# Edge layer 3 of a four-layer graph network: the destination rows added to the source rows by the transfer that gathers them

## The chip, the cores and the metric

The program runs on one core of a Trainium2 chip. The metric is device time in microseconds (us). TensorE is called PE below, VectorE DVE, ScalarE ACT, GpSimd POOL and SyncE SP, as the profile calls them. ACTq, SPq and POOLq are the DMA queues that these engines issue to.

## The reference

A graph has 50,000 nodes with 160 numbers each (64 scalars and 32 vectors of three components) and 50,000 edges, sorted by their destination node. Four layers follow each other; each ends with a residual sum and a layer norm. The change lies in the fourth, layer 3, an attention layer over edges:

```python
s_n, v_n = _equiv_layernorm(s, v, gamma_s, beta_s, gamma_v)
msg_s = (s_n @ Ws_src)[src] + (s_n @ Ws_dst)[dst]
msg_v = (v_n . Wv_src)[src] + (v_n . Wv_dst)[dst]          # einsum over channels
w1 = rbf @ W_rbf
m1_s, m1_v = _cg_tp(msg_s, msg_v, y0, y1, w1 ...)           # first tensor product, with weights per edge
a = leaky(m1_s @ W_alpha) . alpha_dot                       # four heads
alpha = segment softmax of a over dst
val = sigmoid and gates of (m1 @ W_val)
m2 = _cg_tp(val, y0, y1, w2 ...)                            # second tensor product
out = node + (segment_sum(alpha * (m2 @ W_vlin), dst)) @ Wp
```

`msg` is the part that the change touches: for every edge, a row of 160 numbers looked up by the source node, plus a row looked up by the destination node.

## The kernel before

The layers alternate between node passes and edge passes. A pass over nodes before layer 3 writes two tables to HBM: `table_a`, the mapped rows to be looked up by source, and `table_c`, those to be looked up by destination. `edges_layer3` then walks over the edges in T = 98 steps of 512 (SUB = 4 tiles of P = 128 edges, an edge to a partition). It goes from the last edge to the first and hands partial sums down from step to step. All numbers are fp32.

Each engine has its own stream of instructions, written out by `rolled` (L71): it is given a list of stages `(f, lag)`, and in round s it issues, in the order of the list, `f(s - lag)` for each. A stage with a third number runs for that many more rounds. The first rounds and the last ones are written out; the others are a loop of two rounds a turn (its `period`; four on SP and POOL). Engines wait for each other with semaphores alone (`reach` waits until a count is there), and an engine that waits at one instruction does nothing that stands behind it. In layer 3 the lists are, in the order of issue in round s:

| engine | stages of round s, in order |
|---|---|
| SP | load the indices of step s, edge features of s-1, masks of s-3, destinations of s-4, store sums of s-7 |
| POOL | `gather(s)`: four row gathers from `table_a`, four from `table_c` |
| PE | `turn_top(s-4)`, `heads_and_sums(s-4)`, `turn_logits(s-3)`, `weights(s-1)`, `logits_values(s-2)` |
| ACT | `exponentials(s-4)`, `take_second(s-4)`, `take_first(s-2)`, `gate(s-2)` |
| DVE | `make_sel(s-4)`, `subtract_top(s-4)`, `softmax_values(s-3)`, `weigh(s-4)`, `maxima(s-3)`, `hand_down(s-4)`, `first_product(s-1)` |

The stages around the change, with the names and lines that stand in the rows:

- `gather` (L373, its transfers at L381) fetches by index, one transfer for each tile and table, into `rows_in[k][p]` (`e_g`), two buffers for each table. It waits until `rows` says that step t-2 has been read.
- `first_product` (L1911) on DVE adds the two gathered tiles into one tile `rows`: columns 64 to 127 a second time into columns 160 to 223 (L1914, 128x256), then all 160 columns (L1915, 128x640). The copied columns are there so that the cross product can read three neighbouring components from any start. Then `tp1.emit` (L547) forms the first tensor product from `rows` and the edge weights `w` in PSUM (`wh_ps`), and raises `messages`.
- `weights(t)` (L1759) on PE makes `w` in `wh_ps`. That tile also holds the head rows of an older step, so it waits until `weigh` (L1973 to L1984) has read those and raised `weighted`.
- `logits_values(t)` (L1768, L1784 to L1786) on PE waits for `messages` of step t, transposes them, and maps them to logits and values. ACT moves each transposed tile out of PSUM (`take_first`, L1849), and `gate` (L1875 to L1879) reads the results; the last of its five instructions raises `values_taken`.
- `heads_and_sums(t)` (L1768, L1792, L1794, L1801) on PE waits for `messages` of step t+3, the step that `first_product` finished one round before, and for `messages2` of step t. Its head rows go to `wh_ps`, where `weigh` reads them.
- `hand_down` (L1994) on DVE stands ahead of `first_product`, and `make_sel` (L409) of the next round behind it.

A case of the same copy exists in layer 0: there ACT repeats the 64 columns of a gathered tile at L723.

Of the kernel before, what the change touches and what calls it, by code (L numbers as in the profile page):

```python
# [21 lines left out]
ALU = mybir.AluOpType  # L22
# [33 lines left out]
def reach_gate(eng, sem, count, gate):  # L56

    if isinstance(count, int) and count <= 0:
        return
    eng.wait_ge(sem, count)  # L60
    eng.sem_inc(gate, 1)
# [269 lines left out]
class EdgeCommon:  # L331


    def __init__(self, pr, ctx, sig, tables, sums, rows_read, row_width=D, banks=2, chained=False):
# [5 lines left out]

        for n in ("gathered0", "gathered1", "joined"):
            sig[n] = pr.lasting.enter_context(nc.semaphore(f"{pr.name}_{n}"))
            sig.kept.append(n)
        sb = lambda name, shape, dt=F32: ctx.enter_context(nc.sbuf_tensor(f"{pr.name}_{name}", shape, dt))
        self.gather_idx = [sb(f"e_gidx{p}", [P, 3 * SUB], I32) for p in range(4)]
        self.rows_in = [[sb(f"e_g{k}_{p}", [P, SUB, row_width]) for p in range(2)] for k in range(len(tables))]
        self.drow = [sb(f"e_drow{p}", [P, STEP + 2], I32) for p in range(2)]
# [25 lines left out]
    def gather(self, pool, t, p4):  # L373

        sig, p = self.sig, p4 % 2

        reach_gate(pool, sig[self.rows_read], t - 1, sig["pool_gate"])
        reach_gate(pool, sig[f"index_loaded{p4}"], dma_count(t, p4, 16, 4), sig["pool_gate"])
        for j in reversed(range(SUB)):
            for k, (table, slot) in enumerate(self.tables):  # L380
                pool.indirect_dma_start(  # L381
                    out=self.rows_in[k][p][:, j, 0:D], out_offset=None, in_=table,
                    in_offset=bass.IndirectOffsetOnAxis(ap=self.gather_idx[p4][:, slot * SUB + j:slot * SUB + j + 1], axis=0),
                ).then_inc(sig[f"gathered{p}"], 16)
# [1265 lines left out]
def edges_layer3(pr):  # L1650
# [8 lines left out]
    with ExitStack() as ctx:  # L1659
# [4 lines left out]
        width = D + HEADS  # L1664
        ec = EdgeCommon(pr, ctx, sig, [(pr.table_a, 0), (pr.table_c, 2)], pr.sums[3], "rows", banks=1, chained=True)
        tp1 = TensorProduct(pr, ctx, sig, True, "tp1")
        tp2 = TensorProduct(pr, ctx, sig, True, "tp2")
        feat = two("feat", [P, STEP])
        rows = sb("rows", [P, SUB, D + 2 * NV])
        rows2 = sb("rows2", [P, SUB, D + 2 * NV])  # L1670
# [61 lines left out]
        def _(pool):  # L1732
# [7 lines left out]
            for p in range(2):  # L1740
                pool.memset(feat[p][:, :], 0.0).then_inc(sig["msg_zeroed"], 1)
                pool.memset(handed[p][:, :], 0.0).then_inc(sig["msg_zeroed"], 1)
            rolled(pool, T, [(lambda t, p: ec.gather(pool, t, p), 0)], 4)

# [99 lines left out]
        def _(act):  # L1844
# [26 lines left out]
            def gate(t, p):  # L1871
# [7 lines left out]
                act.activation(values[p][:, :, NS:P], tail_ps[:, :, :], ACT.Copy).then_inc(sig["values_taken"], 1)  # L1879

            act.wait_ge(sig["out_zeroed"], 4)
            rolled(act, T, [(exponentials, 4), (take_second, 4, 1), (take_first, 2), (gate, 2)])

        @block.vector
        def _(dve):
# [25 lines left out]
            def first_product(t, p):  # L1911
                a, b = ec.rows_in[0][p], ec.rows_in[1][p]
                ec.gathered(dve, t, p)
                dve.tensor_tensor(rows[:, :, D:D + 2 * NV], a[:, :, NS:NS + 2 * NV], b[:, :, NS:NS + 2 * NV], ALU.add)  # L1914
                dve.tensor_tensor(rows[:, :, 0:D], a[:, :, :], b[:, :, :], ALU.add).then_inc(sig["rows"], 1)  # L1915
                reach(dve, sig["rows"], t + 1)
                reach(dve, sig["w"], t + 1)

                reach(dve, sig["mapped"], tiles_before_first(t - 2) + SUB)
                tp1.emit(dve, t, p, rows, wh_ps, "messages")  # L1920

# [64 lines left out]
            def hand_down(t, p):  # L1986
# [5 lines left out]
                for c, per_head in [(0, 16)] + [(NS + NV * i, 8) for i in range(3)] + [(D, 1)]:  # L1992
# [5 lines left out]

            rolled(dve, T, [(lambda t, p: ec.make_sel(dve, t, p), 4), (subtract_top, 4), (softmax_values, 3),
                            (weigh, 4), (maxima, 3), (hand_down, 4), (first_product, 1)])  # L2000

# [120 lines left out]
```

## Time and profile before

| what | value |
|---|---|
| median of 3 runs | 7539.46 us (7527.52 to 7551.96) |
| the profiled execution | 7544.61 us |
| its span, first to last instruction | 7542.8 us |
| mean granted PE clock | 0.828 of full speed |
| busy over the span | PE 74%, DVE 71%, ACT 50%, POOL 53% |
| layer 3, edge pass | from about 5000 to 6908 us of the span |

The page gives the busy share of each engine over the whole span, and that is a mean over ten passes with different limits. For the change only the layer 3 edge pass matters, so it is read in stretches of time: a window gives each engine's busy time and the PE clock granted in it, and a timeline gives the instructions of an engine in order of time, with the idle time ahead of each and what ended it. An instruction's length in a timeline holds its latency, and the next one often starts before it ends; so lengths in a row add up to more than the time that they take, and starts are what is to be subtracted.

### The profile page before, as it was taken

Reading aid. Unit: us, or ns where it says so; the run is one execution under the profiler, and the core shown is the slowest. Engines: PE = TensorE matmul, PEld = TensorE weight load, DVE = VectorE, ACT = ScalarE, POOL = GpSimd, SP = SyncE. Lnnn points to the kernel's source line nnn. Section 1 sums busy time; section 2 is a strip of 40 time slices with the busy share of each in tenths; the row PEclk is TensorE's granted clock in tenths of the full one; section 3 lists DMA queues with packets and bytes.
Section 4 is the critical chain, followed back from the end, with each engine's and each line's share of the span. In section 5 each row is a group of like instructions: output and inputs, shape, how many; then the busy total and the mean of one; then the engine's idle time right before and its main releaser. Section 6 shows DMA issues by size and latency. Waiting matters only on the chain. (4 is left out here: it accounts for less than half of the span.)

```text
span 7542.8 us, 148009 instructions
## 1 busy us (share of the span) xinstructions
PE 5546.8 (74%) x35088; PEld 5052.1 (67%) x35088; DVE 5334.5 (71%) x19238; ACT 3737.7 (50%) x9415; POOL 3997.5 (53%) x4011
## 2 busy tenths in 40 slices
PE   3449999544588777777999466658888888887777
PEld 3337888444488667776888455557777777776776
DVE  1117888699777644544777566659999999996666
ACT  0004555588655456665555599943333333333444
POOL 6765555576566554444556455544444444443665
PEclk6559999755699989999999788878888888887665
DMA  6764455588655455554555577732222222222555
GB/s 127 119 114 128 140 141 142 154 234 232 181 163 161 130 144 151 149 152 123 150 148 150 142 221 223 222 102 66 68 68 68 69 69 66 68 68 75 162 161 153
DMA packets 811668, 1019.31 MB, mean 135 GB/s; under 512 B 232759, under 2 KB 517048, under 8 KB 811470
## 3 DMA queue, kind: packets, MB, share of 16 engines
q1 hardware_dynamic: 614062, 688.53, 32.2%
q0 software_dynamic: 183424, 297.90, 16.7%
q10 hardware_dynamic: 14112, 32.12, 1.4%
q8 instruction: 23, 0.38, 0.0%
q14 instruction: 47, 0.39, 0.0%
HBM read 623.47 MB, written 394.59 MB: 135 GB/s over the span
## 5 line engine op out<-in xcount | busy, mean ns | idle before, releaser
L494 POOL DMA_INDIRECT n_s_rows<-sums,n_s_idx x1568 | 1566.0, 999 | 1159.4 <-DMA n_s_idx<-first 750.2
L381 POOL DMA_INDIRECT l_e_g<-table_a,l_e_gidx x1176 | 1211.3, 1030 | 1511.0 <-DVE l_rows L1915 585.1
L1849 ACT ACTIVATE l_turned<-l_turn_ps 128x384 f32<-128x384 f32 x784 | 371.3, 490 | 932.7 <-PE l_turn_ps L1768 926.2
L429 ACT ACTIVATE l_e_out<-l_e_sums 128x192 f32<-128x192 f32 (+3 forms) x1568 | 488.1, 311 | 331.9 <-PE l_e_sums L421 137.8
L681 PEld LDWEIGHTS l_m_ps<-l_w,l_turned 128*128 128x128 f32 x3920 | 521.5, 191 | 57.8 <-ACT l_turned L729 55.1
L681 PE MATMUL l_m_ps<-l_w,l_turned 128*128 128x96 f32 (+2 forms) x3920 | 553.3, 272 | 5.6
L1768 PE MATMUL l_turn_ps<-ident,l_tp_msg 128*128 128x128 f32 x2352 | 433.6, 310 | 133.5 <-DVE l_tp_msg L547 111.9
L729 ACT ACTIVATE l_turned<-l_turn_ps 128x384 f32<-128x384 f32 (+1 forms) x784 | 321.7, 435 | 408.4 <-PE l_turn_ps L674 408.3
L381 POOL DMA_INDIRECT l_e_g<-table_x,l_e_gidx x392 | 389.6, 994 | 190.2 <-issue 110.9
L1101 PE MATMUL n_acc_a<-n_w,n_xa 128*128 128x160 f32 x784 | 227.8, 467 | 331.2 <-DMA n_xb<-in_xT_narrow 326.9
L381 POOL DMA_INDIRECT l_e_g<-table_c,l_e_gidx x392 | 400.3, 1021 | 129.4 <-issue 129.4
L210 POOL DMA_INDIRECT first<-first_rows,first_idx x392 | 381.1, 972 | 146.2 <-issue 134.7
L1768 PEld LDWEIGHTS l_turn_ps<-ident,l_tp_msg 128*128 128x128 f32 x2352 | 330.0, 173 | 172.1 <-issue 155.8
L1101 PEld LDWEIGHTS n_acc_a<-n_w,n_xa 128*128 128x128 f32 x784 | 192.7, 311 | 356.4 <-issue 356.4
L261 PE MATMUL p_acc_a<-p_w,p_xa 128*128 128x128 f32 x784 | 197.4, 432 | 317.3 <-DMA p_xb<-in_xT_narrow 308.0
L1759 PE MATMUL l_wh_ps<-l_w,l_feat 128*128 128x224 f32 x784 | 253.8, 488 | 208.6 <-DVE l_weighted L1984 194.2
L261 PEld LDWEIGHTS p_acc_a<-p_w,p_xa 128*128 128x128 f32 x784 | 172.9, 325 | 340.6 <-issue 340.5
L689 PE MATMUL l_e_sums<-l_mapped,l_e_sel 128*128 128x192 f32 (+1 forms) x1568 | 390.9, 331 | 5.9 <-DVE l_mapped L775 3.5
L311 DVE TENSOR_TENSOR p_h<-p_acc_a,attr 128x512 f32<-128x512 f32 x98 | 67.8, 692 | 444.0 <-PE p_acc_b L262 294.9
L1039 PE MATMUL n_f<-n_w,n_x_turn_wide 128*128 128x192 f32 x784 | 229.1, 377 | 199.2 <-ACT n_f L1245 151.5
L1039 PE MATMUL n_f<-n_w,n_turn_wide 128*128 128x192 f32 x784 | 268.0, 433 | 130.1 <-ACT n_turn_last L1033 130.1
L1759 PEld LDWEIGHTS l_wh_ps<-l_w,l_feat 128*128 128x128 f32 x784 | 194.2, 259 | 246.6 <-issue 233.3
(264 smaller groups left out, 18188.7 us busy)
## 6 DMA issues: line engine op xcount, KB each, us to landing
l_e_drow<-in_dst_rows SPq DMA_DIRECT2D x392, 257.0 KB, 3.7
table_x<-n_x SPq DMA_DIRECT2D x196, 320.0 KB
n_x<-table_x SPq DMA_DIRECT2D x196, 320.0 KB, 4.1
table_a<-n_f SPq DMA_DIRECT2D x196, 320.0 KB
sums<-l_e_out SPq DMA_DIRECT2D x98, 384.0 KB, 4.5
sums<-l_e_out SPq DMA_DIRECT2D x98, 328.0 KB
sums<-l_e_out SPq DMA_DIRECT2D x98, 324.0 KB, 4.2
table_a<-p_h ACTq DMA_DIRECT2D x98, 320.0 KB
```

The source lines that it names most:

```text
L210: pool.indirect_dma_start(out=pr.first, out_offset=bass.IndirectOffsetOnAxis(ap=first_idx[p][:, k:k + 1], axis=0), in_=first_rows[p][:, k: ...
L261: pe.matmul(acc_a[p][:, j, :], xa[p][:, j * P:(j + 1) * P], w[:, 0:P], start=True, stop=True)
L381: pool.indirect_dma_start(out=self.rows_in[k][p][:, j, 0:D], out_offset=None, in_=table, in_offset=bass.IndirectOffsetOnAxis(ap=self.gathe ...
L429: act.activation(self.out[p][:, j, 0:self.width], self.o_ps[k % 2][:, 0:self.width], ACT.Copy).then_inc(self.sig["out_ready"], 1)
L494: pool.indirect_dma_start(out=self.rows[p][:, j, :], out_offset=None, in_=self.sums, in_offset=bass.IndirectOffsetOnAxis(ap=self.idx[p][:, ...
L681: mm = pe.matmul(m_ps[:, j, cuts[q]:cuts[q + 1]], turned[k % 2][:, q * P:(q + 1) * P], w[:, c_m + cuts[q]:c_m + cuts[q + 1]], start=True, ...
L689: pe.matmul(ec.o_ps[k % 2][:, 0:width], ec.sel[p][:, j, :], mapped[p][:, j, :], start=True, stop=True).then_inc(sig["summed"], 1)
L1039: pe.matmul(rows[:, :, 0:96], self.wide[:, j, :], weights[:, :, 0:96], start=True, stop=True)
L1101: pe.matmul(acc_a[p][:, j, 0:D], xa[p][:, j * P:(j + 1) * P], w[:, 0:D], start=True, stop=True)
L1759: mm = pe.matmul(wh_ps[:, j, 0:224], feat[p][:, j * P:(j + 1) * P], w[:, c_rbf:c_rbf + 224], start=True, stop=True)
L1768: mm = pe.transpose(turn_ps[k % 2][:, q * P:(q + 1) * P], msg[:, j, q * P:(q + 1) * P], pr.ident[:, :])
L1849: act.activation(turned[k % 2][:, :], turn_ps[k % 2][:, 0:3 * P], ACT.Copy).then_inc(sig["turn_taken"], 1)
```

## The change

The source rows are gathered as before. The destination rows are gathered by a second transfer (`gather_add`) that adds what it reads onto the source rows in SBUF. It is issued by POOL one round later, after a wait for the source rows' landing, and raises `added`. The two DVE additions and the tile `rows` go; the tensor product reads the gathered tile itself, which is now 224 columns wide. The 64 repeated columns are written by a new ACT stage, `copies`, after `added`; DVE waits for it (`rows_doubled`). There are four buffers for gathered rows in place of two times two, so steps are counted modulo four there, and the loops of ACT and DVE have four rounds a turn, as POOL's and SP's had already. The gather now waits for `messages` in place of `rows`.

```diff
@@ -338,12 +338,13 @@
         self.sums, self.width = sums
         width = self.width
 
-        for n in ("gathered0", "gathered1", "joined"):
+        depth = self.depth = 4 if chained else 2
+        for n in [f"gathered{p}" for p in range(depth)] + ["joined"]:
             sig[n] = pr.lasting.enter_context(nc.semaphore(f"{pr.name}_{n}"))
             sig.kept.append(n)
         sb = lambda name, shape, dt=F32: ctx.enter_context(nc.sbuf_tensor(f"{pr.name}_{name}", shape, dt))
         self.gather_idx = [sb(f"e_gidx{p}", [P, 3 * SUB], I32) for p in range(4)]
-        self.rows_in = [[sb(f"e_g{k}_{p}", [P, SUB, row_width]) for p in range(2)] for k in range(len(tables))]
+        self.rows_in = [[sb(f"e_g{k}_{p}", [P, SUB, row_width]) for p in range(depth)] for k in range(len(tables))]
         self.drow = [sb(f"e_drow{p}", [P, STEP + 2], I32) for p in range(2)]
         self.sel = [sb(f"e_sel{p}", [P, SUB, P]) for p in range(2)]
         self.out = [sb(f"e_out{p}", [P, SUB, width]) for p in range(2)]
@@ -372,9 +373,9 @@
 
     def gather(self, pool, t, p4):
 
-        sig, p = self.sig, p4 % 2
-
-        reach_gate(pool, sig[self.rows_read], t - 1, sig["pool_gate"])
+        sig, p = self.sig, p4 % self.depth
+
+        reach_gate(pool, sig[self.rows_read], t - self.depth + 1, sig["pool_gate"])
         reach_gate(pool, sig[f"index_loaded{p4}"], dma_count(t, p4, 16, 4), sig["pool_gate"])
         for j in reversed(range(SUB)):
             for k, (table, slot) in enumerate(self.tables):
@@ -1662,11 +1663,13 @@
         ps = lambda n, shape: ctx.enter_context(nc.psum_tensor(f"l3_{n}", shape, F32))
         two = lambda n, shape: [sb(f"{n}{p}", shape) for p in range(2)]
         width = D + HEADS
-        ec = EdgeCommon(pr, ctx, sig, [(pr.table_a, 0), (pr.table_c, 2)], pr.sums[3], "rows", banks=1, chained=True)
+        ec = EdgeCommon(pr, ctx, sig, [(pr.table_a, 0)], pr.sums[3], "messages", D + 2 * NV, banks=1, chained=True)
         tp1 = TensorProduct(pr, ctx, sig, True, "tp1")
         tp2 = TensorProduct(pr, ctx, sig, True, "tp2")
         feat = two("feat", [P, STEP])
-        rows = sb("rows", [P, SUB, D + 2 * NV])
+        for p in range(4):
+            sig[f"added{p}"] = pr.lasting.enter_context(nc.semaphore(f"l3_added{p}"))
+            sig.kept.append(f"added{p}")
         rows2 = sb("rows2", [P, SUB, D + 2 * NV])
         turned = [sb(f"turned{k}", [P, 3 * P]) for k in range(2)]
         leak, relu, logits = two("leak", [P, SUB, NS]), two("relu", [P, SUB, NS]), two("logits", [P, SUB, HEADS])
@@ -1740,7 +1743,18 @@
             for p in range(2):
                 pool.memset(feat[p][:, :], 0.0).then_inc(sig["msg_zeroed"], 1)
                 pool.memset(handed[p][:, :], 0.0).then_inc(sig["msg_zeroed"], 1)
-            rolled(pool, T, [(lambda t, p: ec.gather(pool, t, p), 0)], 4)
+
+            def gather_add(t, p):
+
+                reach_gate(pool, sig[f"gathered{p}"], dma_count(t, p, 16 * SUB, 4), sig["pool_gate"])
+                for j in reversed(range(SUB)):
+                    pool.indirect_dma_start(
+                        out=ec.rows_in[0][p][:, j, 0:D], out_offset=None, in_=pr.table_c,
+                        in_offset=bass.IndirectOffsetOnAxis(ap=ec.gather_idx[p][:, 2 * SUB + j:2 * SUB + j + 1], axis=0),
+                        compute_op=ALU.add,
+                    ).then_inc(sig[f"added{p}"], 16)
+
+            rolled(pool, T, [(lambda t, p: ec.gather(pool, t, p), 0), (gather_add, 1)], 4)
 
         @block.tensor
         def _(pe):
@@ -1878,8 +1892,16 @@
                 act.activation(values[p][:, :, 0:NS], a_ps[:, :, D:D + NS], ACT.Copy)
                 act.activation(values[p][:, :, NS:P], tail_ps[:, :, :], ACT.Copy).then_inc(sig["values_taken"], 1)
 
+            def copies(t, p):
+
+                rows = ec.rows_in[0][p]
+                reach(act, sig[f"added{p}"], dma_count(t, p, 16 * SUB, 4))
+                act.activation(rows[:, :, D:D + 2 * NV], rows[:, :, NS:NS + 2 * NV], ACT.Copy).then_inc(sig["rows_doubled"], 1)
+
             act.wait_ge(sig["out_zeroed"], 4)
-            rolled(act, T, [(exponentials, 4), (take_second, 4, 1), (take_first, 2), (gate, 2)])
+            by_two = lambda f: lambda t, p: f(t, p % 2)
+            rolled(act, T, [(by_two(exponentials), 4), (by_two(take_second), 4, 1), (by_two(take_first), 2), (by_two(gate), 2),
+                            (copies, 1)], 4)
 
         @block.vector
         def _(dve):
@@ -1909,15 +1931,12 @@
                                   ALU.subtract).then_inc(sig["below"], 1)
 
             def first_product(t, p):
-                a, b = ec.rows_in[0][p], ec.rows_in[1][p]
-                ec.gathered(dve, t, p)
-                dve.tensor_tensor(rows[:, :, D:D + 2 * NV], a[:, :, NS:NS + 2 * NV], b[:, :, NS:NS + 2 * NV], ALU.add)
-                dve.tensor_tensor(rows[:, :, 0:D], a[:, :, :], b[:, :, :], ALU.add).then_inc(sig["rows"], 1)
-                reach(dve, sig["rows"], t + 1)
+                reach(dve, sig[f"added{p}"], dma_count(t, p, 16 * SUB, 4))
+                reach(dve, sig["rows_doubled"], t + 1)
                 reach(dve, sig["w"], t + 1)
 
                 reach(dve, sig["mapped"], tiles_before_first(t - 2) + SUB)
-                tp1.emit(dve, t, p, rows, wh_ps, "messages")
+                tp1.emit(dve, t, p % 2, ec.rows_in[0][p], wh_ps, "messages")
 
             def softmax_values(t, p):
                 reach(dve, sig["relu"], t + 1)
@@ -1996,8 +2015,9 @@
                                             f.to_broadcast([1, HEADS, per_head]), ALU.mult)
                 ins.then_inc(sig["handed"], 1)
 
-            rolled(dve, T, [(lambda t, p: ec.make_sel(dve, t, p), 4), (subtract_top, 4), (softmax_values, 3),
-                            (weigh, 4), (maxima, 3), (hand_down, 4), (first_product, 1)])
+            by_two = lambda f: lambda t, p: f(t, p % 2)
+            rolled(dve, T, [(by_two(lambda t, p: ec.make_sel(dve, t, p)), 4), (by_two(subtract_top), 4), (by_two(softmax_values), 3),
+                            (by_two(weigh), 4), (by_two(maxima), 3), (by_two(hand_down), 4), (first_product, 1)], 4)
 
     finish_pass(nc, sig)
```

What this does to the order on the engines, inside the loop. First ACT, the end of one round and the start of the next, before: `turned` are the moved transposes, `leak` to `values` the five instructions of `gate`, `ex` the first of the next round.

```order
L1849 ACTIVATE l3_turned0<-l3_turn_ps0 128x384
L1849 ACTIVATE l3_turned1<-l3_turn_ps1 128x384
L1875 ACTIVATE l3_leak0<-l3_a_ps 128x256
L1876 ACTIVATE l3_relu0<-l3_a_ps 128x256
L1877 ACTIVATE l3_half_tanh0<-l3_a_ps 128x384
L1878 ACTIVATE l3_values0<-l3_a_ps 128x4x64
L1879 ACTIVATE l3_values0<-l3_e_sums0 128x4x64
L1866 ACTIVATE l3_ex1<-l3_below 128x16
```

And the same place on ACT with the change, where `e_g0_1` is a gathered tile.

```order
L1863 ACTIVATE l3_turned0<-l3_turn_ps0 128x384
L1863 ACTIVATE l3_turned1<-l3_turn_ps1 128x384
L1889 ACTIVATE l3_leak0<-l3_a_ps 128x256
L1890 ACTIVATE l3_relu0<-l3_a_ps 128x256
L1891 ACTIVATE l3_half_tanh0<-l3_a_ps 128x384
L1892 ACTIVATE l3_values0<-l3_a_ps 128x4x64
L1893 ACTIVATE l3_values0<-l3_e_sums0 128x4x64
L53 ISA
L1899 ACTIVATE l3_e_g0_1<-l3_e_g0_1 128x4x64
L1880 ACTIVATE l3_ex1<-l3_below 128x16
```

The copy stands last in its round, behind the whole of `gate`; nothing else on ACT moved.

Then DVE around the start of `first_product`, before: `handed` is `hand_down`, `rows` the two additions, `tp1` the tensor product.

```order
L1994 TENSOR_TENSOR l3_handed0<-l3_e_out1,l3_shrink0 1x4
L53 ISA
L1914 TENSOR_TENSOR l3_rows<-l3_e_g0_1,l3_e_g1_1 128x4x64
L1915 TENSOR_TENSOR l3_rows<-l3_e_g0_1,l3_e_g1_1 128x4x160
L53 REGISTER_ALU
L547 TENSOR_TENSOR l3_tp1_ws<-l3_wh_ps,l3_rows 128x256
L547 TENSOR_TENSOR l3_tp1_msg1<-l3_wh_ps,l3_rows 128x4x64
```

The same place on DVE with the change.

```order
L2013 TENSOR_TENSOR l3_handed0<-l3_e_out1,l3_shrink0 1x4
L53 ISA
L53 REGISTER_ALU
L548 TENSOR_TENSOR l3_tp1_ws<-l3_wh_ps,l3_e_g0_1 128x256
L548 TENSOR_TENSOR l3_tp1_msg1<-l3_wh_ps,l3_e_g0_1 128x4x64
```

The two additions are gone; the product keeps its place, last in the round, and reads the gathered tile.

POOL in the loop with the change (before, a step's eight transfers stood together, source and destination by turns).

```order
L382 DMA l3_e_g0_2<-table_a,l3_e_gidx2 128x160 x4
L60 ISA
L1751 DMA l3_e_g0_1<-table_c,l3_e_gidx1 128x160 x4
L382 DMA l3_e_g0_3<-table_a,l3_e_gidx3 128x160 x4
L1751 DMA l3_e_g0_2<-table_c,l3_e_gidx2 128x160 x4
```

The four adding transfers of a step stand behind the four plain ones of the step after it.

## Rows read from the trace of the kernel before

**Rows 1.** The page, busy time of the engines.

```profile
PE 5546.8 (74%) x35088; PEld 5052.1 (67%) x35088; DVE 5334.5 (71%) x19238; ACT 3737.7 (50%) x9415; POOL 3997.5 (53%) x4011
```

**Rows 2.** Windows: us, then busy us per engine; clock, DMA share.

```profile
6000.00:6500.00 500.00, 403.07 (x2740) 370.82 (x2740) 474.76 (x1358) 179.20 (x498) 223.83 (x209) 0.89 0.24 68
```

**Rows 3.** Tile l_rows: ns minimum/median/maximum, first and last start.

```profile
L1914 DVE TENSOR_TENSOR l_rows<-l_e_g x98: 404/406/470, 5009.5 to 6858.6; 128x256 f32<-128x256 f32 x98
L1915 DVE TENSOR_TENSOR l_rows<-l_e_g x98: 804/805/819, 5009.9 to 6858.9; 128x640 f32<-128x640 f32 x98
```

**Rows 4.** Timeline of DVE: start us, length us, instruction, idle before it.

```profile
6000.65 0.28 DVE L547 TENSOR_TENSOR l_tp_msg<-l_wh_ps,l_tp_dot 128x128 f32<-128x128 f32 x1
...
6008.30 0.55 DVE L1973 TENSOR_TENSOR l_e_h<-l_wh_ps,edge 128x384 f32<-128x384 f32 x1
...
6010.29 0.17 DVE L1984 COPY l_weighted<-l_ex 128x16 f32<-128x16 f32 x1
...
6013.04 0.58 DVE L1994 TENSOR_TENSOR l_handed<-l_e_out,l_shrink 1x64 f32<-1x64 f32 x5
...
6014.82 0.42 DVE L547 TENSOR_TENSOR l_tp_ws<-l_wh_ps,l_rows 128x256 f32<-128x256 f32 x1
...
6019.24 0.28 DVE L547 TENSOR_TENSOR l_tp_msg<-l_wh_ps,l_tp_dot 128x128 f32<-128x128 f32 x1
...
6027.71 0.56 DVE L1973 TENSOR_TENSOR l_e_h<-l_wh_ps,edge 128x384 f32<-128x384 f32 x1 [0.91 <-PE l_wh_ps L1794]
```

**Rows 5.** Timeline of PE, the same columns.

```profile
5015.58 3.32 PE L1759 MATMUL l_wh_ps<-l_w,l_feat 128*128 128x224 f32 x8 [13.28 <-DVE l_tp_msg L547]
...
5992.11 3.07 PE L1759 MATMUL l_wh_ps<-l_w,l_feat 128*128 128x224 f32 x8 [1.92 <-DVE l_weighted L1984]
...
6010.60 1.75 PE L1759 MATMUL l_wh_ps<-l_w,l_feat 128*128 128x224 f32 x8 [2.15 <-DVE l_weighted L1984]
...
6019.81 1.54 PE L1768 MATMUL l_turn_ps<-ident,l_tp_msg 128*128 128x128 f32 x6 [2.32 <-DVE l_tp_msg L547]
```

**Rows 6.** Timeline of ACT, the same columns.

```profile
5995.93 0.87 ACT L1849 ACTIVATE l_turned<-l_turn_ps 128x384 f32<-128x384 f32 x2 [6.45 <-PE l_turn_ps L1768]
...
6001.47 0.42 ACT L1879 ACTIVATE l_values<-l_e_sums 128x256 f32<-128x256 f32 x1
...
6012.80 0.87 ACT L1849 ACTIVATE l_turned<-l_turn_ps 128x384 f32<-128x384 f32 x2 [5.06 <-PE l_turn_ps L1768]
...
6018.33 0.42 ACT L1879 ACTIVATE l_values<-l_e_sums 128x256 f32<-128x256 f32 x1
```

**Rows 7.** Windows of four short stretches, columns as in rows 2.

```profile
5992.10:5995.20 3.10, 3.09 (x10) 2.74 (x11) 3.03 (x9) 0.00 (x0) 0.00 (x0) 0.55 0.33 116
6010.60:6012.40 1.80, 1.80 (x10) 1.75 (x11) 1.76 (x2) 0.00 (x0) 0.00 (x0) 1.00 0.54 181
6019.80:6023.10 3.30, 3.29 (x15) 3.30 (x16) 3.27 (x13) 1.55 (x5) 2.69 (x3) 0.50 0.26 74
5015.50:5019.50 4.00, 3.92 (x12) 3.56 (x13) 0.00 (x0) 0.00 (x0) 2.93 (x4) 0.50 0.22 61
```

**Rows 8.** Groups by line, 5500 to 6500 us: count, busy us, mean ns.

```profile
L1759 PE MATMUL l_wh_ps<-l_w,l_feat 128*128 128x224 f32 x416 | 132.6, 482 | 106.5 <-DVE l_weighted L1984 106.5
```

**Rows 9.** Line 723, a copy of the same shape in another layer.

```profile
L723 ACT ACTIVATE l_e_g<-l_e_g x98: 402/403/417, 584.7 to 1351.2; 128x256 f32<-128x256 f32 x98
```

**Rows 10.** Groups by line of POOL, whole span.

```profile
L381 POOL DMA_INDIRECT l_e_g<-table_c,l_e_gidx x392 | 400.3, 1021 | 129.4 <-issue 129.4
...
L461 POOL DMA_INDIRECT sums<-l_e_rest,open_rows x12 | 18.4, 1534 | 103.0 <-ACT l_e_rest L455 100.2 <-issue 2.7
```

**Rows 11.** Transfers: median us from issue to landing, last column.

```profile
l_e_gidx<-in_edge_index SPq DMA_DIRECT2D x392, 6.0 KB, 3.5
...
sums<-l_e_rest,open_rows POOLq DMA_INDIRECT x12, 3.3
```

**Rows 12.** Timeline of SP.

```profile
6009.28 0.34 SPq L359 DMA_DIRECT2D l_e_gidx<-in_edge_index  x1
```

## The prediction

> **What bounds the kernel now.** I read the page first: no engine is busy more than 74% of the span [rows 1], but that is a mean over ten passes. A window inside the layer 3 edge pass shows the limit there: DVE is busy 474.76 of 500 us, 95%, PE 403.07 [rows 2]. The groups of the two additions give the pace: they run 98 times, the second one from 5009.9 to 6858.9 us, so a round takes (6858.9 - 5009.9) / 97 = 19.06 us [rows 3]. Then I read the timelines of DVE, PE and ACT side by side over two rounds, to see who hands over to whom. The reader is to see a circle in them, which closes once a round:
>
> - `weigh` ends on DVE (L1984, 6010.29 + 0.17 = 6010.46) [rows 4], and 0.14 us later PE, which had stood idle 2.15 us for it, starts `weights` [rows 5].
> - behind `weights` on PE stands `logits_values`; ACT starts to move its first transposes at 6012.80 and ends `gate` at 6018.33 + 0.42 = 6018.75 [rows 6].
> - meanwhile DVE runs `maxima`, `hand_down` (to 6013.04 + 0.58 = 6013.62), the two additions, and the product from 6014.82 to 6019.24 + 0.28 = 6019.52 [rows 4].
> - the product's end lets PE start `heads_and_sums`, which had idled 2.32 us for it [rows 5], and `weigh` of the next round waits for these head rows: 0.91 us at 6027.71, not at all at 6008.30 [rows 4].
>
> So today the product and the pair `logits_values` and `gate` run side by side, both behind `weigh`. DVE is the fuller of the two, PE is close behind it.
>
> **What the change removes.** Two DVE additions of 406 and 805 ns in each of 98 steps [rows 3]. In the timeline they take 6014.82 - 6013.62 = 1.20 us a round [rows 4]. If nothing else moved, DVE's round would be shorter by this, at most 98 x 1.20 = 118 us in all.
>
> **What it adds.** On ACT a copy of 128x256, which takes 403 ns in another layer [rows 9]. On POOL four adding transfers in place of four plain ones. Plain ones take 1.02 us each plus some 0.33 of idle (129.4 / 392) [rows 10]; nothing in the trace adds into SBUF, so the nearest row is the transfer that adds into HBM, 1.53 us [rows 10]. Bounds for the issue: 0.9 us (a little below plain) to 1.53; I take the adding one. POOL then has 4 x 1.35 + 4 x 1.86 = 12.8 us a round, below 19.06 already. The landing is early too. The index of a step is fetched at 6009.28 and lands 3.5 us later [rows 11, 12]; the adding transfers that stand behind that step's gather are for the step before it, which ACT copies two rounds after this. So they are issued by 6013 + 13 = 6026 and, at 3.3 us a landing [rows 11], done by 6029, against a copy that comes after 6050. I cost the transfers at nothing; their cover is more than 20 us.
>
> **What it moves, and where it decides.** The copy is last in ACT's round, behind `gate`, and the product waits for it. ACT is an in-order engine, so the product of step s-1 can't start before `gate` of step s-2 has ended in the same round. And that gate is behind `logits_values`, `weights` and `weigh` of the same round. The two branches that ran side by side now stand in a row. Nothing is queued behind the waiting product on DVE in its round; but its `messages` start PE's `heads_and_sums`, and those hold `weigh`. The new circle, in us:
>
> - `weigh` end to `weights` start: 0.14 [rows 4, 5].
> - `weights` start to the first move on ACT: 6012.80 - 6010.60 = 2.20 where PE was granted its full 2.4 GHz (1.00), 5995.93 - 5992.11 = 3.82 where it was at about 0.55, mostly 1.2 GHz [rows 5 to 7]. The mean `weights` takes 132.6 / 52 = 2.55 (416 records, 8 a round) [rows 8], between 1.75 and 3.07, so the slow kind has a share of (2.55 - 1.75) / 1.32 = 0.61. I take 2.20 + 0.61 x 1.62 = 3.19. PE's wait ahead of it stays the length of `weigh`, so the share should stay.
> - first move to the end of `gate`: 5.95 (5.96 in the other round) [rows 6].
> - the copy: 0.40 long, but ACT overlaps neighbours, so 0.25 to 0.40 and I take 0.30, plus 0.05 to hand over: 0.35.
> - the product: 6019.52 - 6014.82 = 4.70 [rows 4].
> - product end to the next `weigh`: 7.37 where DVE's own work was the longer (6008.30 - 6000.93), 6027.71 - 6019.52 = 8.19 where PE's heads were [rows 4]. In that second case PE ran at 0.50 for its first 3.3 us [rows 7]. With the change PE stands idle from the end of `logits_values` to the end of the product, about 1.6 for `gate` + 0.35 + 4.70 = 6.6 us in place of 2.32. Behind the nearest longer wait, 13.28 us at 5015.58, the clock stayed at 0.50 for 4.0 us [rows 5, 7]. So I take 8.19 and 0.3 for the longer slow stretch: 8.5. Its ends are 7.37 and, with all of the heads at 1.2 GHz, about 10.
> - `weigh`: 6010.46 - 6008.30 = 2.16 [rows 4].
>
> Sum: 0.14 + 3.19 + 5.95 + 0.35 + 4.70 + 8.50 + 2.16 = 24.99 us a round, 5.93 more than 19.06; the 1.20 of the additions are gone from it already. The pass has 97 such intervals, of which the first two or three are not yet full circles: 95 x 5.93 = 563 us. The fill grows as the first adding transfers stand behind two gathers on POOL: one more set of four, 4 x 1.86 = 7 us, I take 10 with the irregular rounds. The profiled execution took 7544.6 us (7542.8 of span), 5 us over the median of the three runs: 7544.6 + 563 + 10 = 8118, say **8120 us**.
>
> On PE's clock the Trainium skill has a rule that speaks against the change ("TensorE: Matmul & The Clock Gate", section "HAM oscillation — how this bites in real kernels"): a loop that leaves TensorE waiting in every round begins each round throttled to half again. By that rule the 7.37 above can't come about, and the 8.50 stands; without it the round would be 1.13 us shorter, 107 us in all. The trace agrees with it so far: 0.50 behind both the 2.32 and the longer wait [rows 5, 7].
>
> **The rivals.**
>
> 1. *The copy gets through ahead of `gate`, and the change is faster.* ACT does stand idle 5.06 us ahead of 6012.80 [rows 6] and the sum has landed long before. If the copy were done by 6013.62, where DVE is free, the product would start 1.20 us earlier, and the time would be 7545 - 118 = 7427, or nearer 7545 where PE's heads (8.19) hold the round instead. Against it: the copy's place in ACT's order, behind instructions that need `weights` of the same round; and the take ahead of it starts 0.8 us before DVE is free, and ends 5 us after.
> 2. *The circle closes, but PE keeps its full clock.* 0.14 + 2.20 + 5.95 + 0.30 + 4.70 + 7.37 + 2.16 = 22.82; 95 x 3.76 + 5 gives 7907. For it: two of five `weights` are fast today. Against it: the longer wait ahead of the heads.
> 3. *PE is slow throughout, or the adding transfers are.* With 3.82, a copy of 0.45 and heads of 10: 27.2, so 95 x 8.2 + 15 gives 8340. The transfers would decide instead only if POOL's round passed 25 us, (25 - 5.4) / 4 = 4.9 us for each adding transfer in place of 1.53.
>
> **How the numbers follow.** The forecast has 0.84, rival 1 has 0.04 (0.01 of it within 0.3%), rival 2 0.06, rival 3 0.06. Its own range: the share of slow `weights` between 0.3 and 1 moves the round by -0.5 to +0.6, the heads between 7.9 and 9.2 by -0.6 to +0.7, the copy by 0.1; not all at once, so about -1.0 to +1.1 us a round, 8025 to 8225. To hold 8 in 10 with the rivals next to it I reach from 7950 to 8240. The three runs of before spread over 24 us, 0.3%; less than that can't be told from no change. Faster 0.03, within 0.3% 0.01, slower 0.96.
>
> **What would show it.** Right: in the profile after, DVE idle some 5 us in every round ahead of the product's first instruction, released by ACT's copy; the copy right behind the last instruction of `gate`; PE idle 6 to 7 us ahead of `heads_and_sums`, released by the product; DVE's busy share in the pass down from 95% to about 68% (17 of 25 us); a round of 24 to 26 us; POOL's waits off the path. Wrong: a round below 19.06 us, or the product released by `w` or by the transfer and not by the copy; or a round near 25 whose idle time stands elsewhere, at POOL above all.

## The result, and the profile after

The changed kernel takes 8238.51 us (median of 4 runs, 8211.78 to 8247.61) against 7542.14 (4 runs, 7527.52 to 7551.96): 1.0919 times as long, 95% interval 1.0888 to 1.0951. The direction and the circle are those of the forecast; the time is 119 us beyond its 8120.

The pass has slowed as a whole. First the page after, the busy time of PE and DVE over the span, and the queue that carries instructions (packets, MB, share).

```profile
PE 5732.3 (70%) x35088; PEld 5245.2 (64%) x35088; DVE 5233.4 (64%) x19042; ACT 3772.3 (46%) x9513; POOL 4171.2 (51%) x4011
...
q14 instruction: 159, 1.30, 0.1%
```

DVE has 101 us less to do than in [rows 1], PE somewhat more, as its matmuls run at a lower clock. The last line matters later; on the page of before it is:

```profile
q14 instruction: 47, 0.39, 0.0%
```

Next the window that answers to [rows 2] (us, busy us of PE, PEld, DVE, ACT and POOL; PE clock, DMA share, GB/s), and the first instruction of the product with its first and last start.

```profile
6000.00:6500.00 500.00, 325.56 (x1974) 303.22 (x1973) 326.92 (x950) 135.86 (x378) 193.29 (x150) 0.76 0.24 50
...
L548 DVE TENSOR_TENSOR l_tp_ws<-l_wh_ps,l_e_g x98: 423/424/426, 5021.8 to 7560.4; 128x256 f32<-128x256 f32 x98
```

DVE is down from 95% to 65% of the window, the clock from 0.89 to 0.76. A round takes (7560.4 - 5021.8) / 97 = 26.17 us, in place of the 19.06 of [rows 3].

The timelines show where the time stands (start us, length us, instruction, idle before it and what ended it). First DVE, one round and the start of the next product.

```profile
6002.44 0.42 DVE L548 TENSOR_TENSOR l_tp_ws<-l_wh_ps,l_e_g 128x256 f32<-128x256 f32 x1 [6.72 <-ACT l_e_g L1899]
...
6006.86 0.28 DVE L548 TENSOR_TENSOR l_tp_msg<-l_wh_ps,l_tp_dot 128x128 f32<-128x128 f32 x1
...
6015.31 0.56 DVE L1992 TENSOR_TENSOR l_e_h<-l_wh_ps,edge 128x384 f32<-128x384 f32 x1 [0.80 <-PE l_wh_ps L1808]
...
6017.31 0.17 DVE L2003 COPY l_weighted<-l_ex 128x16 f32<-128x16 f32 x1
...
6020.06 0.58 DVE L2013 TENSOR_TENSOR l_handed<-l_e_out,l_shrink 1x64 f32<-1x64 f32 x5
...
6027.87 0.42 DVE L548 TENSOR_TENSOR l_tp_ws<-l_wh_ps,l_e_g 128x256 f32<-128x256 f32 x1 [7.23 <-ACT l_e_g L1899]
```

Then ACT over the end of that round: its first move of transposes, the last instruction of `gate`, the copy.

```profile
6021.50 0.87 ACT L1863 ACTIVATE l_turned<-l_turn_ps 128x384 f32<-128x384 f32 x2 [6.50 <-PE l_turn_ps L1782]
...
6027.03 0.42 ACT L1893 ACTIVATE l_values<-l_e_sums 128x256 f32<-128x256 f32 x1
6027.30 0.45 ACT L1899 ACTIVATE l_e_g<-l_e_g 128x256 f32<-128x256 f32 x1
```

And PE: the heads that wait for the product, and `weights`.

```profile
6007.28 1.54 PE L1782 MATMUL l_turn_ps<-ident,l_tp_msg 128*128 128x128 f32 x6 [6.44 <-DVE l_tp_msg L548]
...
6017.63 3.29 PE L1773 MATMUL l_wh_ps<-l_w,l_feat 128*128 128x224 f32 x8 [1.91 <-DVE l_weighted L2003]
```

The reader is to see one circle in these rows. `weigh` ends at 6017.48, `weights` starts 0.15 later, ACT takes its transposes at 6021.50 and ends `gate` at 6027.45; the copy ends at 6027.75, and the product, for which DVE has been free since 6020.64, starts at 6027.87. The product's end in turn lets PE begin its heads, after 6.44 us of idle where [rows 5] had 2.32.

One round in four is longer. The same rows of DVE 50 us later:

```profile
6058.18 0.28 DVE L548 TENSOR_TENSOR l_tp_msg<-l_wh_ps,l_tp_dot 128x128 f32<-128x128 f32 x1
6061.21 0.87 DVE L410 TENSOR_SCALAR l_e_sel<-l_e_drow,dst_f 128x128 f32<-128x128 int32 x4 [2.75 <-issue]
...
6071.19 0.56 DVE L1992 TENSOR_TENSOR l_e_h<-l_wh_ps,edge 128x384 f32<-128x384 f32 x1 [2.63 <-PE l_wh_ps L1808]
```

Between the last instruction of a product and `make_sel` DVE stands still for 2.75 us, waiting for nothing that the profile names ("issue"), and `weigh` then waits longer for PE. `make_sel` is the first stage of the loop's body, so this is the place where the loop branches back. Counted from `weigh` to `weigh` the rounds go 24.9, 24.9, 26.4, 29.5 us, over and over; over the whole pass there are 22 such stalls, of 2.7 to 3.1 us.

How the stall reaches `weigh` stands in ACT and PE: behind `make_sel` on DVE stands `subtract_top` (`below`), which `exponentials` on ACT waits for; and `take_second`, which moves the heads' transposes, stands behind `exponentials`. ACT's waits for `below` from 6000 to 6500 us (us in total, times, longest), and PE's row of that round:

```profile
ACT l_ex L1880 <- DVE l_below L1929: 123.1, 19, 8.6
```

```profile
6063.17 0.69 PE L1806 MATMUL l_wh_ps<-l_w,l_turned 128*128 128x64 f32 x2 [1.93 <-ACT l_turned L1863]
```

ACT waits 8.5 us or more there in the rounds with a stall and 5.7 to 5.8 in the others, in which PE has no such gap in its heads. The rest of the summary of waits in the same window has the circle and that stall, each with its count in some 19 rounds:

```profile
PE l_turn_ps L1782 <- DVE l_tp_msg L548: 124.2, 19, 6.7
...
DVE l_tp_ws L548 <- ACT l_e_g L1899: 102.4, 15, 7.2
...
DVE l_tp_ws L548 <- issue: 22.4, 4, 5.6
...
DVE l_e_sel L410 <- issue: 8.2, 3, 2.7
...
DVE l_e_sel L410 <- PE l_e_sums L422: 5.6, 2, 2.8
```

The last two lines are the five stalls of the window; why two of them carry PE's name is said with the first experiment.

DVE waits for the copy in 15 rounds; in the four others, the rounds right behind a stall, the profile names nothing for the wait of 5.6, though the copy ends right ahead of the product there too.

### The profile page after: what moved, and what is told of

Same layout as the page of the kernel before. It is cut to its first block and busy times, and to the rows that moved or that the text cites. A ratio compares the mean times of both kernels' runs of the same rounds, so it can differ in the third digit from the quotient of the medians.

```text
span 8241.2 us, 147620 instructions
## 1 busy us (share of the span) xinstructions
PE 5732.3 (70%) x35088; PEld 5245.2 (64%) x35088; DVE 5233.4 (64%) x19042; ACT 3772.3 (46%) x9513; POOL 4171.2 (51%) x4011
## 5 line engine op out<-in xcount | busy, mean ns | idle before, releaser
L382 POOL DMA_INDIRECT l_e_g<-table_a,l_e_gidx x1176 | 1155.0, 982 | 2005.2 <-DMA l_e_gidx<-in_edge_index 1288.8
L1782 PE MATMUL l_turn_ps<-ident,l_tp_msg 128*128 128x128 f32 x2352 | 495.7, 351 | 629.2 <-DVE l_tp_msg L548 602.5
L1782 PEld LDWEIGHTS l_turn_ps<-ident,l_tp_msg 128*128 128x128 f32 x2352 | 391.8, 198 | 653.6 <-issue 638.1
L1751 POOL DMA_INDIRECT l_e_g<-table_c,l_e_gidx x392 | 633.1, 1615 | 119.4 <-issue 119.1
L548 DVE TENSOR_TENSOR l_tp_ws<-l_wh_ps,l_e_g 128x256 f32<-128x256 f32 x98 | 41.6, 424 | 656.7 <-ACT l_e_g L1899 527.0
L410 DVE TENSOR_SCALAR l_e_sel<-l_e_drow,dst_f 128x128 f32<-128x128 int32 x1568 | 342.5, 283 | 63.7 <-PE l_e_sums L422 40.7
```

Source lines behind the costliest of these rows:

```text
L382: pool.indirect_dma_start(out=self.rows_in[k][p][:, j, 0:D], out_offset=None, in_=table, in_offset=bass.IndirectOffsetOnAxis(ap=self.gathe ...
L1751: pool.indirect_dma_start(out=ec.rows_in[0][p][:, j, 0:D], out_offset=None, in_=pr.table_c, in_offset=bass.IndirectOffsetOnAxis(ap=ec.gath ...
L1782: mm = pe.transpose(turn_ps[k % 2][:, q * P:(q + 1) * P], msg[:, j, q * P:(q + 1) * P], pr.ident[:, :])
```

## The experiments

The theory to test has two parts: the loss that was forecast is made by the copy's place behind `gate`, and what lies beyond it by the four-round loops of DVE and ACT, through the stall once a turn. Against it stand that the copy and the adding transfers are dear in themselves, wherever they are put, and that the stall comes from the transfers or the four buffers. Four kernels (the changed one and three new ones) cross the two edits: copy behind or ahead of `gate`, loops of four or of two rounds. The kernel before ran beside them at 7533.25 us (9 runs, 7517.24 to 7556.6) and, beside the later four, at 7534.42 (10 runs, 7507.91 to 7548.0).

**The copy ahead of the takes of `first_product`'s results, loops of four kept.**

```diff
-            rolled(act, T, [(by_two(exponentials), 4), (by_two(take_second), 4, 1), (by_two(take_first), 2), (by_two(gate), 2),
-                            (copies, 1)], 4)
+            rolled(act, T, [(by_two(exponentials), 4), (by_two(take_second), 4, 1), (copies, 1), (by_two(take_first), 2),
+                            (by_two(gate), 2)], 4)
```

> The changed kernel with one thing different: ACT's copy of the 64 columns stands between take_second and take_first, not behind gate. Theory A (the product stands behind gate because the copy does): the wait of 6.5 us a round ahead of the product goes, the round falls from 26.5 us to about 18.2 plus 1 us a round for the longer loop, so 19.2, and the time to about 7560 us (7480 to 7640). Rival B (the adding transfers, or POOL, hold the round): the product still waits, now for the transfer, and the time stays over 8000 us.

Measured: 7504.05 us (7484.38 to 7517.34), 0.9955 of before [0.9934, 0.9975]. The round falls from 26.17 to (6830.0 - 5024.1) / 97 = 18.62 us by the product's first instruction:

```profile
L548 DVE TENSOR_TENSOR l_tp_ws<-l_wh_ps,l_e_g x98: 405/405/426, 5024.1 to 6830.0; 128x256 f32<-128x256 f32 x98
```

Moving one instruction past two stages takes 734 us back, and the changed kernel is then a little faster than before. The gap is smaller than the 118 us that the additions were worth, and its waits name the other part:

```profile
DVE l_e_sel L410 <- PE l_e_sums L422: 18.2, 7, 2.7
DVE l_e_sel L410 <- issue: 16.1, 6, 2.8
```

In 1000 us there are 13 such waits, one for every fourth round of 18.8 us. In some the profile names PE's reading of `e_sel`, which had ended long before; all are as long, so that is only the last event it had.

**Loops of two rounds and two buffers, the copy still behind `gate`.** POOL then has to issue the adding transfers of the step before ahead of the plain ones.

```diff
-        depth = self.depth = 4 if chained else 2
+        depth = self.depth = 2
...
-            rolled(pool, T, [(lambda t, p: ec.gather(pool, t, p), 0), (gather_add, 1)], 4)
+            rolled(pool, T, [(gather_add, 1), (lambda t, p: ec.gather(pool, t, p), 0)], 4)
...
+            rolled(act, T, [(exponentials, 4), (take_second, 4, 1), (take_first, 2), (gate, 2), (copies, 1)])
...
+            rolled(dve, T, [(lambda t, p: ec.make_sel(dve, t, p), 4), (subtract_top, 4), (softmax_values, 3),
+                            (weigh, 4), (maxima, 3), (hand_down, 4), (first_product, 1)])
```

> The changed kernel with two buffers of gathered rows in place of four, so that the loops of DVE and ACT have two rounds a turn as before (POOL issues the adding transfers of a step ahead of the next step's gather); the copy still stands behind gate. Theory A (the once in four rounds 2.75 to 3.08 us that DVE stands behind the product is the loading of instructions for a loop of four rounds): the stall goes, every round is 25.0 to 26.4 us as three of four are now, and the time falls by 90 to 110 us to about 8135 (8100 to 8170). Rival B (the stall is one of data, of the destination rows or PE's sums): it stays, and the time is within 0.5% of 8238.

Measured: 8139.62 us (8128.42 to 8151.92), 1.079 of before [1.0767, 1.0812]. That is 99 us less than the changed kernel, and 20 from the forecast. The queue of instructions, the product and DVE's wait for the copy:

```profile
q14 instruction: 47, 0.39, 0.0%
...
L548 DVE TENSOR_TENSOR l_tp_ws<-l_wh_ps,l_e_g x98: 423/424/426, 5024.6 to 7478.8; 128x256 f32<-128x256 f32 x98
...
DVE l_tp_ws L548 <- ACT l_e_g L1900: 248.0, 36, 7.2
```

The stalls at `make_sel` are gone, and with them 112 instruction packets; the wait for the copy is as before this edit. The round is 25.30 us.

**Both edits.** The copy between `take_second` and `take_first`, in the kernel just shown.

```diff
-            rolled(act, T, [(exponentials, 4), (take_second, 4, 1), (take_first, 2), (gate, 2), (copies, 1)])
+            rolled(act, T, [(exponentials, 4), (take_second, 4, 1), (copies, 1), (take_first, 2), (gate, 2)])
```

> Both at once: two rounds a turn, and the copy between take_second and take_first. If the two costs are all that the change brings, the gain of the additions is left: 1.15 us a round on DVE, less what PE's heads take back. About 7460 us (7420 to 7520), faster than before. Rival (the adding transfer has a cost of its own, as POOL now has 13 us of issue a round with two buffers): 7545 or more.

Measured: 7428.03 us (7422.29 to 7447.84), 0.9848 of before [0.9828, 0.9868]. This version beats both kernels. Window of 1000 us, columns as above, the product, and DVE's largest wait:

```profile
5500.00:6500.00 1000.00, 813.08 (x5822) 744.57 (x5820) 955.31 (x2771) 390.54 (x1108) 686.85 (x442) 0.93 0.34 72
...
L548 DVE TENSOR_TENSOR l_tp_ws<-l_wh_ps,l_e_g x98: 404/405/426, 5025.0 to 6765.2; 128x256 f32<-128x256 f32 x98
...
DVE l_e_h L1991 <- PE l_wh_ps L1809: 28.6, 34, 2.2
```

DVE is busy 955 of 1000 us again, the product waits for no copy, and a round takes 17.94 us: 1.12 less than before, against the 1.20 that the additions took in [rows 4]. So the four cases give: copy behind `gate` 711.6 us with loops of two (8139.62 - 7428.03) and 734 with loops of four; the longer loops 99 and 76 us; the additions and all that replaced them -105 (7428.03 - 7533.25).

**The kernel before with loops of four rounds on DVE and ACT.** Nothing else: no adding transfer, no copy, no four buffers. ACT's list is wrapped in the same way as DVE's here.

```diff
-            rolled(dve, T, [(lambda t, p: ec.make_sel(dve, t, p), 4), (subtract_top, 4), (softmax_values, 3),
-                            (weigh, 4), (maxima, 3), (hand_down, 4), (first_product, 1)])
+            by_two = lambda f: lambda t, p: f(t, p % 2)
+            rolled(dve, T, [(by_two(lambda t, p: ec.make_sel(dve, t, p)), 4), (by_two(subtract_top), 4), (by_two(softmax_values), 3),
+                            (by_two(weigh), 4), (by_two(maxima), 3), (by_two(hand_down), 4), (by_two(first_product), 1)], 4)
```

> The kernel before, with nothing of the change but the loops of DVE and ACT written with four rounds a turn in place of two. Theory A (a loop of four rounds has its instructions loaded again in every turn, and DVE stands still for it): 23 turns at 3 to 4 us each, 70 to 95 us slower, about 7630 (7600 to 7650), with DVE idle for some 3 us behind the product once in four rounds. Rival B (the stall belongs to the adding transfers): no change, 7520 to 7565.

Measured: 7636.37 us (7627.82 to 7643.32), 1.0125 of before [1.0103, 1.0147], so 103 us for the same instructions in a longer loop.

```profile
q14 instruction: 158, 1.29, 0.1%
...
DVE l_e_sel L409 <- PE l_e_sums L421: 24.4, 9, 2.8
```

Packets and stalls are those of the changed kernel. The adding transfers and the buffers are cleared of the stall.

**Which of the two loops.** The kernel with both edits, with a loop of four on ACT alone, and on DVE alone (the same lines as above, on one engine).

> The kernel with both changes (e3_both), but ACT's loop of layer 3 written with four rounds a turn, DVE's with two. Theory A (the loading that stalls is that of DVE's loop, 257 rows of instructions against ACT's 133): no difference, 7410 to 7450 us, and no stall behind the product. Rival B (it is ACT's loop): about 7500.

> The kernel with both changes (e3_both), but DVE's loop of layer 3 written with four rounds a turn, ACT's with two. Theory A (DVE's loop is the one that is loaded again in every turn): about 7505 us (7485 to 7530), with DVE idle 2.5 to 3 us behind the product once in four rounds. Rival B (ACT's loop): 7410 to 7450.

Measured: on ACT 7433.81 us (7418.86 to 7439.01), 0.9859 of before [0.9843, 0.9876], against 0.9848 without: no difference that can be told. On DVE 7504.83 (7495.17 to 7525.29), 0.9966 [0.995, 0.9982]: 77 us dearer, and equal to the first experiment, which has both loops at four and four buffers too. The queue on ACT's and then on DVE's version, and DVE's stalls in the second:

```profile
q14 instruction: 48, 0.39, 0.0%
```

```profile
q14 instruction: 158, 1.29, 0.1%
...
DVE l_e_sel L410 <- PE l_e_sums L422: 24.1, 9, 2.8
DVE l_e_sel L410 <- issue: 10.7, 4, 2.8
```

So it is DVE's loop alone. Counted in the traces, with the waits and register steps, a turn of DVE's loop is 304 instructions in the changed kernel and 165 before; of ACT's 177 and 87.

**PE kept busy while it waits.** In the two-round kernel with the copy behind `gate`, 28 matmuls whose result nobody reads are put in PE's idle time ahead of the heads.

```diff
                 reach_gate(pe, sig["fall"], t + 1, sig["pe_gate"])
+                for _ in range(28):
+                    pe.matmul(small_ps[:, 0:P], pr.ident[:, :], pr.ident[:, :], start=True, stop=True)
```

> The kernel with loops of two rounds and the copy behind gate (e2_two_rounds), and 28 more matmuls of 128 columns on PE in every round, ahead of the transposes of turn_top, into columns of PSUM that those transposes or later ones overwrite: work without use, in the 6 to 7 us that PE stands idle for the product. Theory A (part of the loss is PE's clock behind that idle time): the heads start at 2.4 GHz, the time from the product's end to weigh falls from 8.56 to about 7.4 us, where DVE's own work ends, the round from 25.5 to 24.3, the time from 8140 to about 8025 (7990 to 8060). Rival B (the heads take this long at either clock): 8120 to 8160.

Measured: 8016.75 us (7999.31 to 8020.24), 1.0629 of before [1.0611, 1.0647]; 123 us faster for work that does nothing. First the window of the kernel without the filler, then, of the one with it, the window and the filler and first heads in PE's timeline:

```profile
5500.00:6500.00 1000.00, 656.21 (x4146) 610.88 (x4145) 684.86 (x1969) 284.69 (x788) 420.16 (x317) 0.78 0.25 51
```

```profile
5500.00:6500.00 1000.00, 871.52 (x6710) 812.82 (x6709) 715.17 (x2075) 292.10 (x831) 438.66 (x331) 0.95 0.26 54
...
6013.15 6.47 PE L1853 MATMUL l_small_ps<-ident 128*128 128x128 f32 x56
6020.12 0.96 PE L1783 MATMUL l_turn_ps<-ident,l_tp_msg 128*128 128x128 f32 x6
```

The granted clock rises from 0.78 to 0.95, and the first transposes of the heads take 0.96 us in place of the 1.54 in the timeline of after. The stretch from the product's end to the next `weigh` is 7.45 us with the filler and 8.56 without. Some 480 us of the loss against before remain, with DVE still waiting for the copy in every round.

**A destination transfer that overwrites.** The fastest version without `compute_op=ALU.add`, so the source rows are lost: the sum of the two lookups is left out, and only the cost of adding is read from it.

> The kernel with both changes (e3_both), but the transfer of the destination rows writes plainly over the source rows and adds nothing, so the messages are those of the destination rows alone. It prices the adding itself. Theory A (the adding is hidden behind DVE and PE): the time stays at 7428 (7410 to 7450), while POOL's time for one such transfer falls from 1.6 to about 1.0 us. Rival B (with two buffers the adding transfers hold some rounds): 7400 or less.

Measured: 7410.94 us (7396.9 to 7416.38), 0.9835 of before [0.9819, 0.9852], against 0.9848 [0.9828, 0.9868] with adding. The intervals overlap, and the difference of the medians is 17 us, from two jobs; but every run here is below every run with adding (the lowest of those 7422.29, and 7418.86 in ACT's version with four rounds). So adding seems to have a small price, some 20 us at most; two jobs do not settle it. On POOL the difference is plain (count, busy us and mean ns, idle before), with adding and then without:

```profile
L1752 POOL DMA_INDIRECT l_e_g<-table_c,l_e_gidx x222 | 450.5, 2029 | 199.1 <-DMA l_e_g<-table_a,l_e_gidx 148.5 <-issue 50.6
```

```profile
L1752 POOL DMA_INDIRECT l_e_g<-table_c,l_e_gidx x224 | 254.7, 1137 | 208.2 <-DMA l_e_g<-table_a,l_e_gidx 157.0 <-issue 51.2
```

An adding transfer keeps POOL 2.03 us, where the expectation had 1.6, an overwriting one 1.14. With adding POOL is busy 687 of the 1000 us in the window above, so there is room on POOL for the difference.

## Why the prediction came out as it did

The terms of the forecast's circle, as means over the rounds of the pass (worked out from the timelines, us):

| term | predicted | changed kernel | loops of two | loops of two, PE filled |
|---|---|---|---|---|
| `weigh` end to `weights` | 0.14 | 0.15 | 0.15 | 0.15 |
| `weights` to the first move on ACT | 3.19 | 3.06 | 3.44 | 3.13 |
| first move to `gate`'s end | 5.95 | 6.15 | 6.01 | 5.98 |
| copy and hand-over | 0.35 | 0.39 | 0.40 | 0.40 |
| product | 4.70 | 4.70 | 4.70 | 4.70 |
| product's end to the next `weigh` | 8.50 | 9.88 | 8.56 | 7.45 |
| `weigh` | 2.16 | 2.17 | 2.23 | 2.22 |
| round | 24.99 | 26.48 | 25.47 | 24.03 |

- **The step that failed** is the term from the product's end to the next `weigh`: 8.50 forecast, 9.88 measured. It was sized for PE's heads alone. The forecast left out an edit that it had in front of it, the loop of four rounds on DVE: it was given no price and no cover, although a part of the work stands right behind the branch back. In the rounds with the stall the term is 12.8 us, in the others 8.9 in the mean. The stall holds up `subtract_top`, and by it ACT's `exponentials` and its move of the heads' transposes; so PE, already begun, stands idle again for 1.93 us, and is granted 0.50 until about 6068.6, where in the round shown first it has 1.00 from 6010.8. DVE's own work is done at 6068.56, and `weigh` waits for the heads 2.63 us more, against 0.80 in the round shown first. So the stall costs more than its own length. With loops of two the term measured 8.56. The price of the edit is 99 us between the two kernels here, 103 in the kernel before, and 76 to 77 with the copy ahead. The time lies beyond the 8025 to 8225 that the forecast worked out for itself, and inside 7950 to 8240 by 1.5 us; what had been added at that end was for the rivals, so that it holds this loop's price is luck.
- **The circle** closed as it was told, that term apart. DVE's wait is ended by the copy, the copy stands directly behind `gate`, PE idles 6.4 us ahead of the heads (6 to 7 forecast), and DVE's share is 65% (68 forecast). That the copy's place is the cause, and not the copy or the transfer, is shown by the pairs that differ in its place alone: 712 and 734 us.
- **DVE's idle time** was put at "some 5 us" as a sign to look for; it is 5.6 to 7.2, about 6.5 in the mean. The forecast's own terms give that: 0.14 + 3.19 + 5.95 + 0.35 from `weigh`'s end, less 3.16 of DVE's work until `hand_down` ends, is 6.47. The figure in the text was not worked out from them.
- **PE's clock** was weighed rightly in the mean. The forecast chose 8.50 over 7.37 for the heads because of PE's longer idle time; with the idle time filled the term is 7.45, without it 8.56. The 0.3 us for a longer slow stretch fits no single round: over much of the pass with loops of two the rounds have 8.2 and 9.0 by turns. The rule that the forecast named from the Trainium skill ("TensorE: Matmul & The Clock Gate", section "HAM oscillation — how this bites in real kernels") is borne out: the first heads behind the idle time, in the timeline of PE after, are as slow as in [rows 5] (1.54 us; the clock granted from 6007.2 to 6010.5 is 0.50), and the 1.13 us a round put on it measured 8.56 - 7.45 = 1.11. The rival of a full clock was priced at 7907 with fast `weights` as well; the filled kernel takes 8016.75, since PE still stands idle ahead of those and 3.13 us remain there.
- **The transfers at nothing** held for the changed kernel: no wait of its circle is ended by them. The issue on POOL is 1.6 us (1.53 taken), the landing 3.4 (3.3 taken). The groups of POOL and the transfers (the last column of the second line is us to landing):

```profile
L1751 POOL DMA_INDIRECT l_e_g<-table_c,l_e_gidx x392 | 633.1, 1615 | 119.4 <-issue 119.1
...
l_e_g<-table_c,l_e_gidx POOLq DMA_INDIRECT x392, 3.4
```

- **The copy** takes 0.449 us here and 0.403 in [rows 9]; with the hand-over it is 0.04 us a round more than forecast.
- **The rival of a faster kernel** had its price right and its condition wrong for this change: with the copy ahead of `gate` and DVE's loop left at two rounds the time is 7428.03, where the rival said 7427. The copy's place in ACT's order, which spoke against it, decided. That it agrees to 1 us is luck: it took 118 off 7545, and measured were 105 off 7533.

One way through the four kernels splits the whole difference into -105 for the additions and what replaces them, +712 for the copy's place and +99 for DVE's loop. These are differences of the same medians, so their sum, 705, is 8238.51 - 7533.25 and no check of the parts; against the 7542.14 of its own job the changed kernel loses 696. Taken the other way round, the loop has 76 and the copy's place 734.

That the kernel with loops of two comes within 20 us of the forecast is in part luck too: it loses 8139.62 - 7533.25 = 606 us, where 573 were forecast (563 + 10), and the forecast started from 7544.6, which is 11 higher. Its largest miss among the other terms is from `weights` to the first move, 3.44 for 3.19.

One point stays inferred. That the length of DVE's loop causes the stall is shown. That DVE waits there for its own instructions to be fetched again is read from the place, the branch back, and from the packets: 112 more for 22 stalls, five each, with no more on the other instruction queue. The Trainium skill ("Runtime: NRT & Kernel Launch", section "Instruction fetch mechanics") says that a taken branch whose target is no longer in the engine's instruction window has to fetch it before it can go on; the packets and the stall agree. It speaks of blocks of 16 KiB, where the packets here are 1.30 MB / 159 = 8.2 KB each; no run shows how the two belong together, or at what length of body the stall sets in.

## What to carry to other kernels

A small instruction moved to another engine takes its place in that engine's order, and what stands ahead of it there becomes a wait of its reader: write down the new circle before counting what the old engine saves. A longer loop body can be an edit with a price of its own, as here on DVE and not on ACT, even where every instruction in it is the same; look at the instruction queue's packets and at the idle time behind the branch. And where a gain is expected from taking work away, try the place of the new work in two positions: here one line on ACT is the difference between 1.08 and 0.985 of the time.

## What the runs showed of the hardware

- With a DVE loop of 304 to 313 instructions the instruction queue has 158 or 159 packets in all against 47, and DVE stands 2.6 to 3.1 us at the branch back in every turn; with one of 161 to 165 there is neither. With an ACT loop of 174 there is neither (48 packets, no difference in time).
- 28 useless matmuls a round in PE's idle time made the kernel 123 us faster: the granted clock of the stretch went from 0.78 to 0.95.
- An adding transfer into SBUF keeps POOL 1.6 us in the changed kernel, where it lands in 3.4, and 2.03 in the fastest version, against 1.14 there for the same transfer without adding. Why it is longer in the fastest version no run shows.
